# Order of the first loads in an eight-core transformer kernel

**Profile.** One profiled execution on the slowest core, in us unless ns is written; L12 is line 12 of the kernel. 1 busy time (PEld: TensorE's weight loads), 2 busy tenths in 40 slices (PEclk: granted clock), 3 DMA queues, 4 the chain that ended last, 5 costly groups with the idle time before them and its releaser, 6 DMA issues.

```text
span 219.7 us, 4560 instructions; the slowest of 8 cores (202.2 to 219.7 us)
## 1 busy us (share of the span) xinstructions
PE 213.6 (97%) x1474; PEld 201.5 (92%) x1474; DVE 151.6 (69%) x393; ACT 129.8 (59%) x325; POOL 144.0 (66%) x169
## 2 busy tenths in 40 slices
PE   7999999999999999999999999999999989999994
PEld 6599899999999899999999999999898779999993
DVE  3587958646538399655888878887365865588844
ACT  2468866866787720556655666666752617775640
POOL 3455697969592778893867876666453645767741
PEclk9988888888888888888888888888888999999999
DMA  5989589499202889401989998554121202200001
GB/s 129 252 264 226 179 127 300 130 247 268 94 0 71 175 160 295 178 0 36 180 296 311 307 218 273 179 174 146 50 93 65 81 1 61 85 0 3 3 0 48
DMA packets 15175, 31.34 MB, mean 143 GB/s; under 512 B 2304, under 2 KB 7856, under 8 KB 15024
## 3 DMA queue, kind: packets, MB, share of 16 engines
q1 hardware_dynamic: 15152, 31.06, 50.7%
HBM read 30.75 MB, written 0.30 MB: 141 GB/s over the span
## 4 chain that ended last, share of the span: by engine, by line
PE 93%; POOL 2%; DVE 1%; ACT 1%; issue 1%; DVEq 0%; POOLq 0%
PE bank L130 16%; PE bank L131 16%; PE bank L133 16%; PE bank L754 4%; PE bank L397 4%; PE bank L398 4%; PE bank L399 4%; PE bank L701 3%; PE bank L691 2%; PE bank L692 2%; PE bank L204 2%; PE bank L1863 2%; PE bank L762 2%; PE bank L747 2%; PE bank L712 1%
## 5 line engine op out<-in xcount | busy, mean ns | idle before, releaser
L147 POOL TENSOR_TENSOR f_h_l<-f_h,f_h_h 128x256 fp32r<-128x256 f32 x39 | 32.8, 843 | 28.8 <-ACT f_h_h L143 28.8
L130 PE MATMUL bank<-f_xT_h,in_h 128*128 128x256 f32 (+1 forms) x160 | 47.7, 298 | 0.0
L133 PE MATMUL bank<-f_xT_h,in_l 128*128 128x256 f32 (+1 forms) x160 | 47.3, 296 | 0.0
L131 PE MATMUL bank<-f_xT_l,in_h 128*128 128x256 f32 (+1 forms) x160 | 47.3, 296 | 0.0
L147 POOL TENSOR_TENSOR in_l<-in_raw,in_h 128x512 fp32r<-128x512 f32 x26 | 33.8, 1301 | 3.2 <-ACT in_h L143 1.8
L143 ACT ACTIVATE in_h<-in_raw 128x1024 fp32r<-128x1024 f32 x21 | 22.1, 1054 | 19.6 <-PE bank L133 19.6
L130 PEld LDWEIGHTS bank<-f_xT_h,in_h 128*128 128x128 f32 (+1 forms) x160 | 33.2, 208 | 0.0
L133 PEld LDWEIGHTS bank<-f_xT_h,in_l 128*128 128x128 f32 (+1 forms) x160 | 33.2, 208 | 0.0
L131 PEld LDWEIGHTS bank<-f_xT_l,in_h 128*128 128x128 f32 (+1 forms) x160 | 33.2, 208 | 0.0
L130 PE MATMUL bank<-out_h,f_h_h 128*128 128x256 f32 (+1 forms) x82 | 24.9, 304 | 0.0
L133 PE MATMUL bank<-out_h,f_h_l 128*128 128x256 f32 (+1 forms) x82 | 24.1, 294 | 0.0
(11 more groups left out here) (242 smaller groups left out, 614.3 us busy)
## 6 DMA issues: line engine op xcount, KB each, us to landing
in_raw<-in_L_in SPq DMA_DIRECT2D x21, 512.0 KB, 7.7
out_raw<-in_L_out SPq DMA_DIRECT2D x21, 256.0 KB, 7.8
a_wo_raw<-in_L_attn_out SPq DMA_DIRECT2D x4, 512.0 KB, 6.3
taps_sb<-in_taps SPq DMA_DIRECT2D x1, 2048.0 KB, 11.9
f_spread<-weight_rows SPq DMA_DIRECT2D x4, 512.0 KB, 11.2
a_w_raw<-in_L_attn_in SPq DMA_DIRECT2D x6, 256.0 KB, 5.7
a_w_raw<-in_L_attn_in SPq DMA_DIRECT2D x2, 768.0 KB, 5.5
taps_sb<-delayed SPq DMA_DIRECT2D x1, 1408.0 KB, 13.5
```

What stands on the lines that cost most here:

```text
L130: pe.matmul(out, lh, rh, start=start, stop=False, **more)
L131: pe.matmul(out, lh, rl, start=False, stop=False, **more)
L133: return pe.matmul(out, ll, rh, start=False, stop=stop, **more)
L147: return eng.tensor_tensor(dst, src, hi.bitcast(F32), ALU.subtract)
```

**Starting point.**

| | us |
|---|---|
| median of 3 runs (lowest, highest) | 221.44 (221.27, 227.21) |
| the profiled execution's own time | 221.71 |
| its span, slowest of 8 cores (fastest core) | 219.7 (202.2) |
| TensorE busy, share of the span | 213.6, 97% |
| VectorE / ScalarE / GpSimd busy | 151.6 / 129.8 / 144.0 |
| granted TensorE clock, cores 0 and 1 / cores 2 to 7 | 0.999, 1.000 / 0.862 to 0.864 |

**Reference program.**

```python
def _L0_attn_ref(x, Wq, Wk, Wv, Wo):
    q = (x @ Wq).reshape(B, S, 16, 128).transpose(0, 2, 1, 3)
    k = (x @ Wk).reshape(B, S, 4, 128).transpose(0, 2, 1, 3)
    v = (x @ Wv).reshape(B, S, 4, 128).transpose(0, 2, 1, 3)
    q = q * cos + _rotate_half(q) * sin      # and the same for k
    q, k = q * xscale, k * (1.0 / xscale)
    ...                                      # causal softmax attention, four query heads per key head
    return out @ Wo

x = x + _L0_attn_ref(_layernorm(x), L0_attn_Wq, L0_attn_Wk, L0_attn_Wv, L0_attn_Wo)
x = x + ...   # long convolution, 16-expert mixture, spectral attention, long convolution, 8-expert mixture
```

**Patch.** The loads of the x tiles and of the two first query chunks are interleaved, and the rotation table is issued ahead of the first keys and values. No load is added, removed or resized, and what follows them keeps its order.

```diff
-        for b in range(B):
+        for b, c in zip(range(B), range(DC)):
             sp.dma_start(x[:, b, :], dram["x"][b]).then_inc(core.x_loaded[b], 16)
-        for c in range(DC):
             sp.dma_start(w_raw[:, 0, c, 0:GQ], w_in[0, :, c, 0:GQ]).then_inc(first_q_loaded[c], 16)
+        sp.dma_start(rope[:, :], dram["rope"]).then_inc(core.rope_loaded, 16)
         sp.dma_start(w_raw[:, 0, :, GQ:GC], w_in[0, :, :, GQ:GC]).then_inc(first_kv_loaded, 16)
-        sp.dma_start(rope[:, :], dram["rope"]).then_inc(core.rope_loaded, 16)
         for c in range(DC):
             sp.dma_start(w_raw[:, 1, c, 0:GQ], w_in[1, :, c, 0:GQ]).then_inc(second_q_loaded[c], 16)
```

**Estimate beforehand.** The prediction took TensorE to bound the kernel (97% of the span busy); -0.24 us for rotated queries and +0.35 us for late keys and values gave +0.1 us, mostly absorbed: 221.4 us, range 220.6 to 222.3.

**After the run.** The kernel now needs 7.0% less time.

| | before | after |
|---|---|---|
| four executions each, beside each other | 221.27, 221.44, 221.49, 227.21 | 205.68, 206.28, 221.83, 222.69 |
| median | 221.47 | 214.06 |
| repeated later on chip A: median (range) | 221.74 (221.26 to 222.55), 11 executions | 211.00 (205.52 to 216.78), 8 |
| repeated later on chip C | 221.91 (221.58 to 222.66), 11 | 206.24 (205.61 to 211.34), 7 |

The ratio is 0.9304 (95% interval 0.9285 to 0.9322), and 0.9273 (0.9248 to 0.9298) on chip C. It compares the executions in which no die lagged behind the other: after the change those at about 206 us; the medians of all executions stand in the table.

What follows compares the result with a forecast made beforehand.

Steps and rivals of the forecast that it cites:

- 95% on no change: Whole kernel: chance 0.95 of a time within 2%, against 0.02 for faster and 0.03 for slower by over 2%.
- Table and keys-and-values swap places ... 0.35 us lost on TensorE.: First loads: keys and values land last, near 9.38 us, where their projection started near 9.03 us; TensorE loses 0.35 us.
- The second should land by about 4.5 us ... no loss, narrowly: Second x tile, one place back in the queue: lands by about 4.5 us, wanted at 4.68 us, so no loss.
- VectorE's 0.53 us wait for the table: VectorE's wait for the rotation table, until 9.38 us, goes when the table is loaded ahead of keys and values.
- TensorE's 0.24 us for the rotated queries: TensorE's wait for the rotated queries goes along with VectorE's table wait: -0.24 us.
- So what follows should start when it did.: Behind the early stretch: ScalarE idles 1.12 us for the first output weights, until 14.50 us, absorbing most of +0.1 us.
- the prediction's +0.1 us: First 15 us: sum of -0.24 us for rotated queries and +0.35 us for late keys and values, mostly absorbed.
- a late x tile, 1.1 us: Second x tile, behind 256 KB, lands about 1.5 us late; TensorE's work moves about 1.1 us, to 222.5 us; no separate chance.

**Why the prediction was wrong.**

The prediction was 221.4 us (220.6 to 222.3) with 95% on no change. Measured were 214.06 us in the median of four, with a ratio of 0.9304 to the time before, and later 211.0 and 206.24 us on two chips where the kernel before took 221.7 and 221.9 us.

**The main cause.** Before the change TensorE's granted clock fell from full to 0.81 at 11 to 13 us in three of the four pairs of neighbouring cores in the profiled execution, and came back only at 170 to 175 us; the mean clocks of 0.85 to 0.865 show the same for at least one pair in each of the 40 executions recorded by core. A core that this happens to takes about 219.5 us instead of 202.3. The change puts the first keys and values behind the rotation table, TensorE waits before it projects them, in three to eight of the eight cores by the trace (0.44 us in one core of the changed kernel, 0.70 us in one with that swap alone), and with the change the fall comes in few executions. With the swap alone 1 of 14 executions was above 219 us, with the whole change 0 of 15 when repeated (2 of 4 at first), with the kernel before on the same two chips 22 of 22; with the swap and one extra product in the idle time, loads untouched, 5 of 6 were above 219 us on the chip where the swap alone had 0 of 6. So the swap of two loads keeps the clock up, and one product given back to TensorE just before 10 us undoes it. The interleaving of x tiles and query chunks alone left 5 of 8 above 219 us. What is gained is 15.8 us (221.47 to about 205.7) where no later fall comes, and 11 us where one comes at about 147 us.

**"Table and keys-and-values swap places ... 0.35 us lost on TensorE."** The mechanism was right, and the size near in three cores (0.27 to 0.44 us waited in cores 1 to 3); core 4, from whose rows it was worked out, did not wait. Its consequence was not seen: the swap was booked as a small loss, and nearly the whole gain comes with it.

**"The second should land by about 4.5 us ... no loss, narrowly" (of the x tiles).** Wrong. Seven of eight cores used it at 5.41 to 6.15 us, one at 4.76 us; before, all did between 4.67 and 5.33 us. The core whose row carried the argument used it at 5.67 instead of 4.68 us, after 0.71 us of waiting for the load, 4.02 us after its issue. Five cores waited for it (0.32 to 0.97 us); in the other two late ones the first tile was late. The step guessed the landing from the first tile's, 2.03 us after issue, and from "twice its bytes ahead"; ahead of the second tile lie the first tile and a query chunk of 256 KB, three times its bytes. On TensorE the delay cost nothing in core 4, where the second query chunk started at 7.91 us against 7.93 us before; in cores 0 and 5 it started 0.93 and 0.63 us later than before.

**VectorE's 0.53 us wait for the table was to go, and with it TensorE's 0.24 us for the rotated queries.** Right: four cores waited for the table before and none did after, and three cores' TensorE waited for the rotated queries before and none's did after.

**"So what follows should start when it did."** Near the truth at equal clock. In the profiled executions cores at full clock took 202.6 to 203.0 us after the change and 202.2 and 202.4 before; in the repetitions their medians were 203.1 us on both chips against 202.3 and 202.5 us before. So the order of the loads in itself costs 0.6 to 0.8 us, and the prediction's +0.1 us was too small. With the swap alone these cores took 202.9 us on the first of the two chips, with the interleaving alone 202.6 us, so most of it goes with the swap.

**The step that failed.** The sum was of durations at one clock, and it left the clock as it was: a term put at nothing without a reason. The runs show in its place a 17 us term, 202.4 against 219.7 us for a core. The table of cores ahead of it had two cores at 202 us and full clock and six at 219 us and 0.863, with no core between: a 17 us switch, which flips within the first 13 us, right behind the stretch that the change touches. The strongest rival named was a late x tile, 1.1 us; it should have been that the switch flips the other way, priced at 221.7 - 219.7 + 202.4 = 204.4 us.

**What stays open.** What it is about the swap that keeps the clock up is shown only so far: one unused product in the idle time undoes it. Whether the idle time itself counts, the work saved, or how the cores' starts lie to each other, no run separates. Idle time in a core did not decide its fate: in the changed kernel's first trace cores 2 and 3 idled 0.36 and 0.26 us between 8 and 10 us and fell, cores 4 and 5 0.00 and 0.12 us and did not. A wait of TensorE's that gave two cores 0.53 and 0.67 us and six next to none changed nothing (6 of 6 above 219 us), but on a chip on which the change was not run. A later start of TensorE's work and the interleaving alone each left 5 of 8 above 219 us, and by pairs of cores 8 and 6 of 32 fell early against 23 of 44 before, so other disturbances of the first 10 us seem to help too, if less. How many executions end at 206 and how many at 211 us differs from chip to chip (1 of 8 against 4 of 7 below 207 us), and nothing here explains it. Executions at 227.85 to 228.16 us came in three of the variants, with pairs at a mean clock of 0.82 and about 225 us; they have no trace.

**What to carry to other kernels.**

Look at spans and granted clocks by core before adding up durations. Where cores that do the same work fall into two groups, the step between them is a price of its own, and a change near the moment at which the clock falls may move it, by far more than the waits it adds or removes. The time is that of the slowest core, so it is short only if every pair escapes. It can therefore look settled (43 of 43 executions above 221 us) while its pairs are not (on one chip only 25 of 44 pairs fell), and a small change can tip it. Compare counts of executions, and on one chip: medians of a few mix the outcomes.

**What the runs showed of the hardware that was not expected.**

- The clock is lowered by pairs of neighbouring cores, not by die: one execution after the change had cores 0, 1, 4 and 5 at full clock and 2, 3, 6 and 7 at 0.863. By the Trainium skill, "TensorE: Matmul & The Clock Gate", Part 1, the limiter takes the whole die to 13/16; that level is what the traces show (0.81), its reach is not.
- All eight cores can keep TensorE at full clock to the end of this kernel, with TensorE busy for about 96% of a span on random float32 input (194.8 of 203.6 us in a trace of the kernel with that swap alone). In the two executions of the change at 205.68 and 206.28 us all eight spans lay between 202.3 and 204.2 us at mean clocks of 0.998 to 1.000. By the same section of the Trainium skill they would be at 13/16 after 5 to 20 us; these executions were not.
- After an early fall the lowered clock lasts about 160 us (from 12 to between 170 and 175 us) and ends with TensorE fully busy (5.00 of 5 us); the core stays at full clock after it.
- One unused 256-column product of 0.59 us before 10 us cost 16 us at the end in 5 of 6 executions: with the swap alone the median was 206.34 us, with the product added 222.27 us on the same chip.
- A fall costs a core 17 us when it comes at 12 us (219.5 against 202.3 us) and 5.5 us when it comes at about 147 us (208.1 against 202.6 us).
